# A decoder block on one core: the experts' down projection in fp32r parts, with the gates on the up products

### What does this kernel compute?

```python
logits = xt @ w_gate                                   # (1024, 8)
top_logits, sel = jax.lax.top_k(logits, 2)
probs = jax.nn.softmax(top_logits, axis=-1)
h = silu(einsum('td,edh->eth', xt, w1)) * einsum('td,edh->eth', xt, w3)   # h of width 256
y = einsum('eth,ehd->etd', h, w2)
yk = y[sel.T, arange(T)[None, :], :]
x = x + einsum('ktd,tk->td', yk, probs)
```

### What does the change do?

- The down product takes the weights as stationary operand and lets 512 tokens move. It is made of three fp32r products for each of the two halves of the hidden width, six matmuls per chunk, and the eight experts of a half of the tokens accumulate in one PSUM bank. The result is transposed once per half and added to `res`.
- The gates therefore have to be on the hidden values. A half's gates are transposed by TensorE, copied by ScalarE, written to DRAM by four DMAs, and read back by two DMAs that give all 128 partitions all 8 x 512 gates of the half. VectorE multiplies the second up product by them (`gate_up`), GpSimd multiplies by the silu (`hidden`), ScalarE takes the high part and VectorE the low part.
- All expert weights are split once (ScalarE high, GpSimd low), one split in each of the steps n = 3 to 14, and loaded from n = 0 on, one or no load per step. The splits in the expert chunks go away.
- To find room, the attention's row buffers are reused in the expert part, the self- and cross-attention parts share buffers, and `fresh_rows` lives in DRAM. The down product follows two chunks behind instead of one.

```diff
-FIRST_WEIGHTS = 12
+FIRST_SPLIT = 3
+BEHIND = 2
...
+        rest_x, parts_x = rest, parts
...
+        wide_gates = [room[:, 0:HB, :].bitcast(F32).rearrange("p r x -> p (r x)").rearrange("p (e t) -> p e t", e=NE)
+                      for room in (q_room, k_room)]
...
-        for k in range(CHUNKS + 1):
+        for k in range(CHUNKS + BEHIND):
             if k < CHUNKS:
                 items += [("up", k, c) for c in range(NC)]
-            if k >= 1:
-                items.append(("down", k - 1, 0))
+            if k >= BEHIND:
+                items.append(("down", k - BEHIND, 0))
...
+        GATE_STEP, GATE_ITEM = (NA - 1, 2), ("up", 4, 0)
+        WIDE_STEP, WIDE_ITEM = (NA - 1, 3), ("up", 5, 0)
...
+        SPLITS = NE + NE // 2
+        WEIGHT_STEPS = [0, 1, 2, 3, 5, 6, 7, 8, 9, 10, 11, 12]
...
+            def widen_gates(half):
+                sp.wait_ge(gatesT_taken, half + 1)
+                for b in range(HB):
+                    sp.dma_start(gate_rows[half, :, b, :], gatesT[b * NE:(b + 1) * NE, half, :]).then_inc(gates_out, 16)
+                if half == 0:
+                    sp.wait_ge(sb_ready, UNITS)
+                else:
+                    sp.wait_ge(max_done, UNITS)
+                sp.wait_ge(gates_out, (half + 1) * HB * 16)
+                for j in range(2):
+                    es = slice(j * HB, (j + 1) * HB)
+                    sp.dma_start(wide_gates[half][:, es, :],
+                                 gate_rows[half, es].rearrange("e b t -> (e b t)").rearrange("(o x) -> o x", o=1)
+                                 .to_broadcast([P, HB * HB * P])).then_inc(gates_wide[half], 16)
...
             def down(k):
+                half, e = divmod(k, NE)
                 if k == 0:
                     pe.wait_ge(r_taken, NA)
-                if k >= 2:
-                    pe.wait_ge(y_taken, k - 1)
-                pe.wait_ge(hid_done, NC * (k + 1))
-                for bb in range(HB):
-                    for c in range(NC):
-                        mm = pe.matmul(bank_r[k % 2][:, bb * P:(bb + 1) * P], hid[:, k % 2, c, bb * P:(bb + 1) * P],
-                                       w2_sb[:, k % NE, c, :], start=(c == 0), stop=(c == NC - 1))
-                mm.then_inc(down_ready, 1)
+                for c in range(NC):
+                    pe.wait_ge(hid_hi_done, NC * k + c + 1)
+                    for w, h in ((w2_lo, hid_hi), (w2_hi, hid_hi), (w2_hi, hid_lo)):
+                        if h is hid_lo:
+                            pe.wait_ge(hid_lo_done, NC * k + c + 1)
+                        mm = pe.matmul(bank_r[half][:, :], w[:, e, c, :], h[:, k % 2, c, :],
+                                       start=(e == 0 and c == 0 and w is w2_lo),
+                                       stop=(e == NE - 1 and c == NC - 1 and h is hid_lo), skip_group_check=True)
+                mm.then_inc(down_ready if e < NE - 1 else y_ready, 1)
...
+                    if (n, g) == (NA, 0):
+                        turn_gates(0)
...
+            def hidden_hi(k, c):
+                act.wait_ge(hid_done, NC * k + c + 1)
...
+                act.activation(hid_hi[:, k % 2, c, :], hid[:, k % 2, c, :], ACT.Copy).then_inc(hid_hi_done, 1)
...
-            def add_expert(k):
+            def gate_up(k, c):
                 half, e = divmod(k, NE)
-                dve.wait_ge(down_ready, k + 1)
-                if e == 0:
-                    dve.wait_ge(gates_done, half + 1)
...
+                dve.wait_ge(up_ready, NC * k + c + 1)
+                if e == 0 and c == 0:
+                    dve.wait_ge(gates_wide[half], 32)
+                if k >= 2:
+                    dve.wait_ge(hid_done, NC * (k - 2) + c + 1)
+                dve.tensor_tensor(gated[:, k % 2, c, :], up_banks[c][1][:, :], wide_gates[half][:, e, :], ALU.mult)\
+                    .then_inc(gated_done, 1)
...
+            def hidden(k, c):
+                pool.wait_ge(silu_done, NC * k + c + 1)
+                pool.wait_ge(gated_done, NC * k + c + 1)
...
+                pool.tensor_tensor(hid[:, k % 2, c, :], silu_sb[:, k % 2, c, :], gated[:, k % 2, c, :], ALU.mult)\
+                    .then_inc(hid_done, 1)
...
                     for kind, k, c in items_behind(n, g):
...
                         if kind == "up":
-                            hidden(k, c)
-                        else:
-                            add_expert(k)
+                            gate_up(k, c)
+                            if c == 0 and k >= 1:
+                                hidden_lo(k - 1, 1)
+                            if c == 1:
+                                hidden_lo(k, 0)
+            hidden_lo(CHUNKS - 1, 1)
+            add_y(1)
+            add_y(2)
```

More of the change, by code:

```diff
@@ L125, in decoder_block @@
         gate_sb = sb("gate_sb", [P, NE], F32)
-        w_hi = sb("w_hi", [P, 2, 2, NHID], F32R)
-        w_lo = sb("w_lo", [P, 2, 2, NHID], F32R)
-        w2_sb = sb("w2_sb", [P, NE, NC, P], F32)
+        w_hi = sb("w_hi", [P, NE, 2, NHID], F32R)
+        w_lo = sb("w_lo", [P, NE, 2, NHID], F32R)
+        w_room = sb("w_room", [P, 2, 2, 2, NHID], F32)
+        w2_hi = sb("w2_hi", [P, NE, NC, P], F32R)
+        w2_lo = sb("w2_lo", [P, NE, NC, P], F32R)
         res = sb("res", [P, NB, P], F32)
@@ L150, in decoder_block @@
         parts = sb("parts", [P, 2, PARTS, P], BF16)
[L151 to L154, removed]
+        rest_x, parts_x = rest, parts
+        q_room = sb("q_room", [P, NB, NH * P], BF16)
+        k_room = sb("k_room", [P, NB, NH * P], BF16)
+        q_rows = q_room[0:ROWS, :, :].rearrange("p b (h t) -> p b h t", h=NH)
+        k_rows = k_room[0:ROWS, :, :].rearrange("p b (h t) -> p b h t", h=NH)
         v_aug = sb("v_aug", [P, NB, NH, DH + 1], F32)
@@ L177, in decoder_block @@
         gates = sb("gates", [P, NB, NE], F32)
[L179 to L182, removed]
+        wide_gates = [room[:, 0:HB, :].bitcast(F32).rearrange("p r x -> p (r x)").rearrange("p (e t) -> p e t", e=NE)
+                      for room in (q_room, k_room)]
+        gatesT = sb("gatesT", [HB * NE, 2, P], F32)
+        silu_sb, hid = [q_room[:, at:at + 2, :].bitcast(F32).rearrange("p k (c t) -> p k c t", c=NC) for at in (HB, HB + 2)]
+        gated = k_room[:, HB:HB + 2, :].bitcast(F32).rearrange("p k (c t) -> p k c t", c=NC)
+        hid_hi = sb("hid_hi", [P, 2, NC, HB * P], F32R)
+        hid_lo = sb("hid_lo", [P, 2, NC, HB * P], F32R)
+        yT = probs[:, 0:2, :]
+        fresh_rows = nc.dram_tensor("fresh_rows", (FRESH, NH * P), BF16, kind="Internal").ap()
+        gate_rows = nc.dram_tensor("gate_rows", (2, NE, HB, P), F32, kind="Internal").ap()
         scratch = nc.dram_tensor("scratch", (NA, PARTS, DH, NH * P), BF16, kind="Internal").ap()
@@ L206, in decoder_block @@
         k_zero, k_ones = sem("k_zero"), sem("k_ones")
-        fresh_zero, fresh_one = sem("fresh_zero"), sem("fresh_one")
+        fresh_kept = sem("fresh_kept")
         v_one = sem("v_one")
@@ L251, in decoder_block, with weights_of, w2_room @@
         EARLY_UP = (NA - 1, 3)
-        FIRST_SPLITS = [(NA - 2, 2), (NA - 1, 3)]
-        GATE_STEP, GATE_ITEM = (NA - 1, 2), 4
+        GATE_STEP, GATE_ITEM = (NA - 1, 2), ("up", 4, 0)
+        WIDE_STEP, WIDE_ITEM = (NA - 1, 3), ("up", 5, 0)
+        Y_COPY, Y_TURN, Y_ADD = ("up", NE + BEHIND, 0), ("up", NE + BEHIND, 1), ("up", NE + BEHIND + 1, 0)
+        def weights_of(i):
+            if i < NE:
+                return w_room[:, i // 2 % 2, i % 2], w_hi[:, i], w_lo[:, i]
+            pair = i - NE
+            es = slice(2 * pair, 2 * pair + 2)
+            return w2_room(pair), w2_hi[:, es], w2_lo[:, es]
+        def w2_room(pair):
+            return w_room[:, pair // 2, pair % 2].rearrange("p a (c d) -> p a c d", d=P)
+        SPLITS = NE + NE // 2
+        WEIGHT_STEPS = [0, 1, 2, 3, 5, 6, 7, 8, 9, 10, 11, 12]
         def items_behind(n, g):
@@ L268, in decoder_block, with wait_down @@
         up_banks = [bank_a, bank_b]
+        def wait_down(engine, k):
+            if k < NE - 1:
+                engine.wait_ge(down_ready, k + 1)
+            elif k == NE - 1:
+                engine.wait_ge(y_ready, 1)
+            else:
+                engine.wait_ge(down_ready, k)
         block = stack.enter_context(nc.Block())
@@ L335, in _ @@
             stack_self(3)
+            sp.wait_ge(q_zero[NB - 1], 1)
+            sp.dma_start(fresh_rows[1:FRESH], q_room[PAD_ROW + 1:SHIFT_ROW + 2, NB - 1, :]).then_inc(fresh_kept, 16)
+            sp.dma_start(fresh_rows[0:1].rearrange("o (a t) -> o a t", a=NH // GH), one_rows[0:1].unsqueeze(1).to_broadcast([1, NH // GH, GH * P]))\
+                .then_inc(fresh_kept, 16)
             for n in range(FIRST, NA):
@@ L343, in _ @@
                     if b == 0:
-                        sp.wait_ge(fresh_one, 1)
+                        sp.wait_ge(fresh_kept, 32)
                     sp.wait_ge(sb_ready, NU * (b + 1))
```

(175 more changed lines are left out.)

34 lines of the change are left out of this document (12 added, 22 removed).

### What does the profiler show before the change?

How to read it: one execution, slowest core, us unless ns; L and a number is a source line. 1 busy time by engine, 2 the same in 40 slices (tenths; PEclk the granted TensorE clock), 3 DMA queues, 4 the chain that set the end, 5 groups by cost and what they waited for, 6 DMA issues and landing times.

```text
span 211.3 us, 5141 instructions
## 1 busy us (share of the span) xinstructions
PE 195.9 (93%) x1836; PEld 148.0 (70%) x1836; DVE 148.5 (70%) x442; ACT 108.9 (52%) x232; POOL 91.3 (43%) x144
## 2 busy tenths in 40 slices
PE   6798779959999999999999989999999999999993
PEld 2497446646676766776566556688888888888883
DVE  7787778657877877888888777676566556555554
ACT  8575636566677676676566746422328222222220
POOL 7354252682122222667555674554334443334300
PEclk9999999999999999999999975999999999999999
DMA  4836687464565466764533490000000001000001
GB/s 122 236 76 143 160 197 162 99 143 82 140 139 115 113 123 129 155 136 109 126 86 111 144 293 3 2 0 5 0 0 3 0 0 50 3 0 0 0 3 50
DMA packets 32834, 18.27 MB, mean 86 GB/s; under 512 B 22738, under 2 KB 31130, under 8 KB 32810
## 3 DMA queue, kind: packets, MB, share of 16 engines
q1 hardware_dynamic: 32810, 17.95, 36.1%
HBM read 11.35 MB, written 5.77 MB: 81 GB/s over the span
## 4 chain that ended last, share of the span: by engine, by line
PE 61%; DVE 11%; POOL 3%; issue 3%; ACT 1%; DVEq 0%; ACTq 0%
PE bank_r L498 14%; PE bank_r L456 6%; PE bank_b L436 4%; PE bank_a L419 4%; PE bank_b L484 4%; PE bank_b L486 4%; PE bank_b L485 4%; PE bank_a L485 3%; PE bank_a L484 3%; PE bank_a L486 3%; PE bank_m L575 3%; DVE neg_max L804 3%; PE bank_m L548 2%; PE bank_a L423 2%; PE bank_n L594 2%
## 5 line engine op out<-in xcount | busy, mean ns | idle before, releaser
L804 DVE TENSOR_REDUCE neg_max<-bank_a 128x4 f32<-128x512 f32 x64 | 42.8, 677 | 3.5 <-PE bank_a L419 3.4
L734 ACT ACTIVATE probs<-bank_b 128x512 f32<-128x512 f32 x64 | 37.8, 599 | 9.2 <-PE bank_b L436 9.2
L498 PEld LDWEIGHTS bank_r<-w_sb,hid 128*128 128x128 f32 x256 | 30.7, 192 | 1.2
L498 PE MATMUL bank_r<-w_sb,hid 128*128 128x128 f32 x256 | 31.1, 275 | 0.0
L678 ACT ACTIVATE silu_sb<-bank_a 128x512 f32<-128x512 f32 x16 | 9.6, 598 | 35.3 <-PE bank_a L486 35.3
L419 PE MATMUL bank_a<-k_rows,q_rows 96*128 96x128 bf16 x256 | 24.7, 221 | 2.2 <-DMA k_rows<-scratch 1.4
L456 PE MATMUL bank_r<-probs,v_aug 128*9 128x128 f32 x512 | 26.6, 281 | 0.0
L1120 POOL TENSOR_SCALAR_AFFINE_SELECT probs<-probs 128x512 f32<-128x512 f32 x32 | 20.5, 651 | 12.2 <-ACT probs L734 12.0
L436 PE MATMUL bank_b<-q_rows,k_rows 96*128 96x128 bf16 x256 | 25.5, 223 | 0.0
L419 PEld LDWEIGHTS bank_a<-k_rows,q_rows 96*128 96x128 bf16 x256 | 16.3, 98 | 9.1 <-issue 3.0
L436 PEld LDWEIGHTS bank_b<-q_rows,k_rows 96*128 96x128 bf16 x256 | 19.1, 100 | 4.7 <-issue 0.6
(11 more groups left out here) (142 smaller groups left out, 392.2 us busy)
## 6 DMA issues: line engine op xcount, KB each, us to landing
q_rows<-scratch SPq DMA_DIRECT2D x16, 192.0 KB, 3.7
k_rows<-scratch SPq DMA_DIRECT2D x16, 192.0 KB, 3.9
w_sb<-in_L_ffn_w_dram SPq DMA_DIRECT2D x12, 256.0 KB, 3.4
scratch<-parts SPq DMA_DIRECT2D x8, 320.0 KB, 3.6
scratch<-parts_x SPq DMA_DIRECT2D x8, 320.0 KB, 3.6
q_rows<-fresh_rows SPq DMA_DIRECT2D x8, 72.0 KB
ctx_sb<-in_ctx_dram SPq DMA_DIRECT2D x1, 512.0 KB, 4.4
res<-in_x_dram SPq DMA_DIRECT2D x1, 256.0 KB, 3.8
```

Of the source, the lines that this page charges most:

```text
L498: mm = pe.matmul(bank_r[k % 2][:, bb * P:(bb + 1) * P], hid[:, k % 2, c, bb * P:(bb + 1) * P], w2_sb[:, k % NE, c, :], start=(c == 0), sto ...
L734: act.activation(probs[:, u % PR, :], bank_b[u % 2][:, :], ACT.Exp, scale=SCALE)\
L804: dve.tensor_reduce(neg_max[:, n % 2, g * GH:(g + 1) * GH], bank_a[u % 2][:, :].rearrange("p (h k) -> p h k", h=GH), AX.X, ALU.max, negate ...
```

### What were the times without the change?

| what | value |
|---|---|
| time, median of 3 | 213.56 us (213.18 to 213.57) |
| the profiled execution: time, span | 213.04 us, 211.3 us |
| granted TensorE clock, mean | 0.984 |
| TensorE matmul busy | 195.9 us (93%) |
| VectorE busy | 148.5 us (70%) |
| ScalarE busy | 108.9 us (52%) |
| GpSimd busy | 91.3 us (43%) |
| chain that ended last | PE 61%, DVE 11%, POOL 3%, issue 3%, ACT 1% |
| largest line of that chain | the down product, PE L498, 14% |

### What happened to the run time?

Slower: a run takes 10.9% more time than it did.

| | before | after |
|---|---|---|
| time, median of 4 | 213.56 us | 238.66 us |
| ratio to before | | 1.109 (95% interval 1.099 to 1.119) |
| the profiled execution: time, span | 213.04, 211.3 us | 235.60, 233.8 us |
| granted TensorE clock, mean | 0.984 | 0.934 |
| busy: PE, DVE, ACT, POOL | 195.9, 148.5, 108.9, 91.3 us | 197.0, 164.4, 133.0, 122.0 us |

Ratios are used for whole kernels and the spans of profiled executions for their parts.

The account below looks back on a forecast made before the run. TensorE was taken as the limit in the expert part. From 213.56 us, less 5.1 saved, plus 10.5 for the gates, 1.5 at the end and 1.5 for handovers, clock and splits: 222 us, 216 to 228 in 8 of 10 cases.

Parts of the forecast that it names:

- The wait for the first gates: Start of the expert part: VectorE stands until the gates land, TensorE runs dry after about 1.5 us; a loss of 10.5 us.
- the trip: First gates after their transposition: copy, DRAM write and read-back, landing near 145.5 us, some 12 us late.
- The second half's gates: Expert part, second half of the tokens: gates asked for three chunks ahead should just arrive in time.
- The saving: Down product in the expert chunks: 1.38 us in place of 1.70, 0.32 us a chunk, 5.1 us in 16 chunks.
- the end: After the last chunk: last hidden values pass four engine steps before the down product, then the sum is transposed; about 1.5 us more.
- The splits in the attention: Weight splits moved into the attention; with longer handovers and a lower clock they may cost another 1.5 us together.
- Longer handovers and the clock: Interleaved steps and lower clock after the idle time; together with the splits in the attention they may cost 1.5 us.

### Why the forecast of 222 us was too low

The measured 238.7 us lie outside the range of 216 to 228 us, on the side that was forecast.

The outcome has no single cause. By the trace 22.5 us of span came together from the wait for the first gates (8.6 us in the interleaved steps), GpSimd's weight subtractions that held VectorE up in the attention (4.6 us over before, 5.9 us over the same stretch without them), longer handovers in the other interleaved steps (5.9 us), a later start (3.8 us), less about 1 us in the self-attention behind it, and 0.8 us in the last ten chunk steps and the end, where the saving of the steady chunks was lost again. With the wait, the subtractions and GpSimd's product with the silu taken out together the kernel took 215.7 us, 1.012 times the time of before.

- **The wait for the first gates, said to cost 10.5 us: right, and nearly in size.** VectorE, which multiplies by them, stood 8.8 us, and from chunk 0 to 1 it took 13.9 us where it had been 5.4. Without the wait the kernel ran at 1.063 times the time before in place of 1.109, about 10 us less. From the transposed gates to the first product the trip took 9.8 us, 2 us less than forecast. The second half's gates came in time, as forecast: VectorE's first product with them waited for no DMA.
- **The saving, said to be 5.1 us: right for a chunk, wrong in the sum.** Steady chunks fell from 4.58 to 4.18 us, 0.40 each, where 0.32 were forecast. But only those won whose handovers hid behind TensorE. The last ten chunk steps and the end took 55.9 us before and 56.7 after: nine saved 3.5 us together, one lost 2.5 where TensorE waited for the copy of the first half's sum, and the end took 1.8 us more (forecast 1.5).
- **The splits in the attention, set at a part of 1.5 us: the step that failed.** The forecast took them as nearly free, with no row that showed what they would do to VectorE. But VectorE was busy for 86 to 91% of the time between 90 and 120 us before the change, and while GpSimd subtracted for 1.27 us VectorE's cast of 16 elements took 1.08 in place of 0.16 us. VectorE is what TensorE waited for. With the subtractions replaced by ScalarE's copies the kernel ran at 1.080 in place of 1.109, and the attention ended 6.0 us earlier.
- **Longer handovers and the clock, in the same 1.5 us: failed too.** From chunk 1 to 5 it took 25.9 us where it had been 20.1. There each hidden value passes VectorE, GpSimd, ScalarE and VectorE in fixed orders that also hold the attention's last steps, so that a late product delays a normalisation, and this TensorE. Taking GpSimd's product out, with the wait and the subtractions already gone, took the kernel from 224.8 to 215.7 us; whether by the shorter way of the values or by what GpSimd no longer held up on VectorE stays open. The half clock behind the wait was a small part: with TensorE kept busy in the wait the next step was 1.5 us shorter, and the kernel's ratio of 1.102 could not be told from 1.109. The buffers were another small part: a third one shortened one step by 1.1 us, and from chunk 0 to the issue of the last store it took 85.1 us with it and 84.8 without, as the next step ran at a lower granted clock (0.68 in place of 1.00).
- **The start was left out of the forecast.** The second accumulator of the attention was copied at 48.6 us in place of 44.8. All kernels with the changed start show TensorE waiting 1.8 to 2.0 us there for the DMA that puts the shifts (the maxima, transposed) in place; it is issued right behind the new stores of `fresh_rows`, and the first load of expert weights follows in the same queue. Some also have a lower granted clock behind that wait: 0.83 between 35 and 45 us in the changed kernel, 0.66 where the copy came at 50.0 us, 1.00 where it came at 46.9. Which of the new DMAs is to blame was not tried, and with one profile for each kernel it is not shown whether the lower clock goes with the kernel or with the execution.

### What carries over to other kernels?

Moving work to an idle engine is free only if it does not share ports with the engine that is short: for each GpSimd instruction that is added, look at what VectorE does in the same microsecond, and take its duration from there. A DRAM round trip inside fixed instruction orders stops every engine that stands behind its first reader, so put its start well ahead of that reader. And a saving per chunk counts only in the chunks that the engine really bounds; where other work is interleaved, count the handovers instead.

### What did the runs show of the hardware?

- VectorE and GpSimd held each other up both ways: VectorE's `xn` of 128x128 took 0.34 us alone and 1.28 us beside GpSimd's product, and GpSimd's product, 1.27 us at its shortest, took 1.62 us where it began 0.2 us into a subtraction of VectorE's. VectorE's reductions of the maxima, which read PSUM, took 677 ns on average before and after: not every instruction was held up.
- A product or difference of 128x512 float32 in SBUF took 1.27 to 1.29 us on GpSimd and 0.68 us on VectorE, 1.9 times as long. The Trainium skill, "GPSIMD Engine Reference", section "4.1 Engine selection", says about twice for operations with two inputs; the traces agree.
- After TensorE had stood still for 7.2 us, its fp32r matmuls of 512 columns started 0.43 us apart (granted clock at its lower level, 1.2 GHz) in place of 0.23 us, and 28 idle matmuls in the wait kept the clock at its higher level, 2.4 GHz.
